# Layer 3's attention: the rotation of keys ends on VectorE three steps later, the gathered rows are summed a step sooner, ScalarE copies one unit's probabilities in each batch

**Trace summary.** One profiled execution on the slowest core, in us unless ns is written; L12 is line 12 of the kernel. 1 busy time (PEld: TensorE's weight loads), 2 busy tenths in 40 slices (PEclk: granted clock), 3 DMA queues, 4 the chain that ended last, 5 costly groups with the idle time before them and its releaser, 6 DMA issues. The chain is left out here.

```text
span 1956.0 us, 28224 instructions
## 1 busy us (share of the span) xinstructions
PE 1787.9 (91%) x9401; PEld 1280.2 (65%) x9401; DVE 1121.0 (57%) x3199; ACT 743.3 (38%) x1713; POOL 275.9 (14%) x291
## 2 busy tenths in 40 slices
PE   6999898989999799999978799999889998999789
PEld 4666554656676557888857578887645555565565
DVE  5788785656777653232248582102346677666666
ACT  5656654355555311111136313221144443344421
POOL 2100301121110220000061130000121112011114
PEclk9999899989999999999989899999989999999899
DMA  7653303221111233455354666335221112001263
GB/s 235 173 188 101 108 1 106 78 71 27 44 39 49 90 106 113 156 170 167 116 175 152 234 227 237 126 111 172 66 75 41 41 41 60 24 24 36 85 198 114
DMA packets 171310, 213.99 MB, mean 109 GB/s; under 512 B 17177, under 2 KB 137634, under 8 KB 171042
## 3 DMA queue, kind: packets, MB, share of 16 engines
q1 hardware_dynamic: 160114, 184.63, 29.7%
q0 software_dynamic: 10496, 27.28, 4.4%
q10 hardware_dynamic: 560, 0.27, 0.0%
HBM read 149.99 MB, written 57.93 MB: 106 GB/s over the span
## 5 line engine op out<-in xcount | busy, mean ns | idle before, releaser
L1309 PEld LDWEIGHTS a_t<-kept_ident,a_probs 128*128 128x128 f32 x1280 | 141.7, 144 | 103.2 <-issue 70.7
L1293 PE MATMUL a_s<-a_kT,a_qT 32*128 32x256 f32 (+2 forms) x1024 | 183.1, 465 | 20.4 <-ACT a_probs L1450 9.8
L1309 PE MATMUL a_t<-kept_ident,a_probs 128*128 128x128 f32 x1280 | 181.9, 285 | 21.4 <-DVE a_probsT L1692 17.6
L1326 PE MATMUL a_o_bank<-a_probsT,a_v 128*64 128x256 f32 (+1 forms) x1280 | 170.0, 396 | 15.7 <-ACT a_o_raw L1480 11.6
L1692 DVE COPY a_probsT<-a_t 128x512 f32<-128x512 f32 x280 | 179.2, 680 | 1.9 <-PE a_t L1309 1.8
L758 POOL DMA_INDIRECT slots_in<-f_xn,f_slot x88 | 85.6, 973 | 414.1 <-DVE f_slot L535 390.3
L2854 PE MATMUL r_bank<-r_w,r_hT 128*128 x624 | 139.3, 379 | 1.0 <-DVE r_hT L2998 1.0
L1293 PEld LDWEIGHTS a_s<-a_kT,a_qT 32*128 32x128 f32 (+1 forms) x1024 | 87.5, 187 | 75.8 <-issue 38.1
L2854 PEld LDWEIGHTS r_bank<-r_w,r_hT 128*128 128x128 f32 x624 | 118.4, 190 | 22.8 <-issue 7.5
L1444 ACT ACTIVATE a_probs<-a_s,a_negmax 128x512 f32<-128x512 f32 x128 | 86.7, 682 | 119.9 <-DVE a_negmax L1674 119.5
L1454 ACT ACTIVATE a_probs<-a_s,a_negmax 128x256 f32<-128x256 f32 x256 | 102.0, 473 | 78.1 <-DVE a_negmax L1678 77.8
(11 more groups left out here) (397 smaller groups left out, 3156.6 us busy)
## 6 DMA issues: line engine op xcount, KB each, us to landing
r_firsts<-in_f_w SPq DMA_DIRECT2D x27, 1024.0 KB, 5.2
r_firsts<-in_f_w SPq DMA_DIRECT2D x46, 512.0 KB, 4.4
slots_in<-a_zeros SPq DMA_DIRECT2D x8, 2048.0 KB, 13.8
half_in<-a_zeros SPq DMA_DIRECT2D x8, 1024.0 KB, 10.2
a_share_of<-shares_out SPq DMA_DIRECT2D x32, 256.0 KB, 3.9
r_w<-in_f_w SPq DMA_DIRECT2D x8, 1024.0 KB, 5.9
r_xg<-slots_in SPq DMA_DIRECT2D x28, 256.0 KB, 3.1
slots_out<-r_y SPq DMA_DIRECT2D x28, 256.0 KB, 2.2
```

What stands on the lines that cost most here:

```text
L1293: last = nc.tensor.matmul(out, qT[rows, e % 2, m, c, t * P:(t + 1) * P], kT[rows, e % 2, c, :], start=True, stop=True)
L1309: last = nc.tensor.transpose(bank[:, n * P:(n + 1) * P], src, ident[:, :])
L1326: last = nc.tensor.matmul(o_bank[g * R:(g + 1) * R, 0:SEQ], v[:, e % 2, kt, h, :], probsT[:, half, i, kt, :], start=(kt == 0), stop=(kt == ...
```

**Starting point.**

| what | us |
|---|---|
| median of three runs | 1953.58 |
| the profiled execution's own time | 1957.75 |
| its span | 1956.0 |
| TensorE busy | 1787.9 (91%) |
| VectorE busy | 1121.0 (57%) |
| ScalarE busy | 743.3 (38%) |
| GpSimd busy | 275.9 (14%) |
| attention of layer 3, about | 1410 to 1860 |
| mean granted clock of TensorE | 0.965 of full |

**Task.**

```python
x = x + tanh(g_xattn[i]) * attention_i(layernorm(x), ctx)
x = x + tanh(g_ffn[i]) * experts_i(layernorm(x))
```

```python
q = (ln @ Wq) * scale
k = concat([rope_rotate_k(xn @ Wk), ln @ Wk])   # 256 context keys, 256 latent keys
v = concat([xn @ Wv, ln @ Wv])
out = softmax(q @ k.T) @ v
return out @ Wo
```

**Change tried.**

1. `newest_x` moves from step 1 to step 0 in layer 3 (X_AT is 3 there; in layer 1 it is 2, and nothing moves). `x_ask` stays in step 1. With `newest_x` GpSimd's gathers for two batches further move to step 0.
2. `ON_ACT` gets unit 0 of batches 1 to 7: its two turned banks are copied by ScalarE in step 2, not by VectorE.
3. The additions of the rotation are VectorE's, for batches 1 to 7, in step 4 (`TURN_AT`), behind the output rows and ahead of `extra`. Those of batch 0 stay on GpSimd, in the opening.

```diff
@@ -876,7 +876,8 @@
         if head is not None:
-            extra[start + X_AT - 2] += [("newest_x", e, 0), ("x_ask", e, 0)]
+            extra[start + X_AT - (3 if X_AT > 2 else 2)].append(("newest_x", e, 0))
+            extra[start + X_AT - 2].append(("x_ask", e, 0))
         extra[start + X_AT - 1].append(("norm_x", e, 0))
...
@@ -885,7 +886,8 @@
     COUNT_LAG = 2
-    ON_ACT = set()
+    ON_ACT = {e * NU + U_OF["rope"] + 1 - LAG_T for e in range(1, BATCH)} if cfg.rope else set()
+    TURN_AT = U_OF["rope"] + 3 if cfg.rope else None
...
@@ -1162,10 +1164,10 @@
         @block.gpsimd
         def _(pool):
-            def rotate(e):
+            def rotate_first():
                 for j in range(NC_ // 2):
-                    pool.wait_ge(rope_moved[j], 16 * (P // half) * (e + 1))
-                    nc.gpsimd.tensor_tensor(kT[:, e % 2, 2 * j:2 * j + 2, 0:SEQ], k_cos[:, j, :, :], k_turn[:, j, :, :],
+                    pool.wait_ge(rope_moved[j], 16 * (P // half))
+                    nc.gpsimd.tensor_tensor(kT[:, 0, 2 * j:2 * j + 2, 0:SEQ], k_cos[:, j, :, :], k_turn[:, j, :, :],
                                             ALU.add).then_inc(rope_done, 1)
...
@@ -1185,8 +1187,6 @@
-                if cfg.rope and u == U_OF["rope"] and b + 1 < BATCH:
-                    rotate(b + 1)
                 for kind, e, n in extra[s]:
...
@@ -1568,6 +1568,12 @@
+            def rotate(e):
+                for j in range(NC_ // 2):
+                    dve.wait_ge(rope_moved[j], 16 * (P // half) * (e + 1))
+                    nc.vector.tensor_tensor(kT[:, e % 2, 2 * j:2 * j + 2, 0:SEQ], k_cos[:, j, :, :], k_turn[:, j, :, :],
+                                            ALU.add).then_inc(rope_done, 1)
...
@@ -1705,6 +1711,8 @@
+                if cfg.rope and u == TURN_AT and b + 1 < BATCH:
+                    rotate(b + 1)
                 for kind, e, n in extra[s]:
```

More of the change, by code:

```diff
@@ L1179, in _ @@
             if cfg.rope:
-                rotate(0)
+                rotate_first()
             kept.clear_retired()
```

**After the run.** Faster: a run takes 1.0% less time than it did.

The changed kernel takes 1939.11 us in the median of five runs (1935.37 to 1941.7). The kernel before, run five times beside it, takes 1957.75 (1952.74 to 1961.71). The ratio is 0.990, with a 95% interval of 0.988 to 0.991: faster by about 1%. The forecast was 1933.0 with a range of 1924 to 1944. The profiled execution of the changed kernel took 1941.7 us, with a span of 1940.0.

A forecast was written before the change was run, and what follows sets the result against it. TensorE sets the pace, losing time at step 3's wait and to its clock behind it. Waits 16.6, clock 9.4, batch 0 1.0, less 0.4, 2.8 and 3.2, give 20.6 us: 1933.0 from the median 1953.58, range 1924 to 1944.

The forecast's parts named there:

- The waits of step 3: Layer 3 attention, batches 1 to 6: TensorE's waits for turned banks and x go, 13.5 and 3.1 us.
- what held the question: Norm's question on VectorE, held by GpSimd's additions: 1.0 us in batch 2, 2.35 in batches 4 and 6; then 0.17 throughout.
- The departure noted in the prediction: Trace against the skill's port rule: VectorE did not get in between GpSimd's two additions of 1.26 us.
- the rotation on VectorE is hidden: Step 4: two additions, 1.3 us a batch, hidden by 0.7 us; 9 us at most if the cover goes.
- the copies on ScalarE: Step 2, batches 1 to 7: two copies of 0.59 us leave VectorE; TensorE finds both banks copied by over 2 us.
- batches 4 and 6: Step 1: sum ahead of the slot count charged 2.8 us of waits for both, and 3.2 for clock falls.
- batch 0: No ScalarE copies there: gains 1.0 us, keeps a wait of about 1.8 and its fall of the clock.
- The clock's term: Batches 2 to 6: clock falls behind step 3's wait go, (3.4 + 4 x 1.7) x 0.93, given as 9.4 us.
- Rival (a): Only the waits come back, not the clock: 14.4 us less some 2 for small waits, 1941; chance 0.14.
- (b): Rival: the clock also holds in batches 0, 4 and 6: 27 us, 1926.5; chance 0.12.
- (c): Rival: step 3's wait stays and is ScalarE's, its copies late; within 3 us of 1953; chance 0.05.
- (d): Rival: wait moves to step 1's second rotary product and grows, if the sum takes 2.76 us; 1960; chance 0.04.

The follow-up runs named there:

- first pair: First profiled executions of the kernel before and the changed kernel; stage 422.0 and 397.8 us, whole times 1957.75 and 1941.7 us.
- second pair: Both kernels run and traced once more, unchanged: medians 1957.42 us (before) and 1938.51 us (changed), ratios 0.999 and 0.990.
- The first experiment: Changed kernel with the rotation's additions back on GpSimd in step 1; 1944.48 us, ratio 0.993 to the kernel before.
- both repairs: Changed kernel plus ScalarE copying batch 0's unit 0, slot count ahead of the sum, two routing gate choices split, extra ScalarE copies; 1929.65 us, ratio 0.986.

**Why the prediction was right, and where it was off.**

**Right: the place and its cause.** The waits of step 3 in batches 1 to 6 are gone. Batches 1 and 2 have the clock at 1.00, and batch 2 takes 48.17 us where about 48.5 was expected. That each of the two moves matters, the waits and the stage of the parts alone and of the parts left out show. The terms of the sum, put to the batches they stand in, against what the two pairs of traces gave (us shorter):

| | to b1 | b1 | b2 | b3 | b4 | b5 | b6 | b7 to end | all |
|---|---|---|---|---|---|---|---|---|---|
| the sum | 1.0 | 1.8 | 5.5 | 3.7 | 1.9 | 5.1 | 1.7 | 0 | 20.7 |
| first pair | 2.2 | 2.0 | 5.5 | 4.0 | 2.0 | 5.4 | 3.3 | -0.2 | 24.2 |
| second pair | 2.3 | 2.2 | 3.5 | 2.7 | 3.2 | 5.4 | 2.5 | 0.1 | 22.0 |

The close fit of batches 2 and 3 in the first pair is in part luck: the sum took its waits and its clock from that very trace of before, and in the other trace of the same kernel the same batches had less to lose.

**Right: what held the question.** With GpSimd's additions gone it takes 0.17 us in the median and 0.24 at most, also where the question stands as late as before (rotation alone: 0.17). The waits then fall by the time of the hold, batch by batch, as the table of that experiment shows. The first experiment shows the hold on the next operation that meets them: 1.76 us instead of 0.74. The Trainium skill, SBUF — State Buffer, "Who interferes with whom", names `tensor_scalar` among the operations that can take the shared port pair, and says that the other engine then blocks for the whole of an instruction; these rows agree. The departure noted in the prediction stands, since the additions of before kept one operation from VectorE over both of them.

**Right: the rotation on VectorE is hidden.** Forecast 0.61 to 0.70 us each, measured 0.685; the maxima of step 5 in batch 1 end at 1520.49 and the scores of step 6 begin at 1522.39. Done twice it costs nothing that can be measured in the whole time.

**Wrong in its reason: the copies on ScalarE.** The step by which TensorE "finds both banks copied by over 2 us" and "both waits of step 3 go" gave ScalarE's copies a part in it. Its times came true (the copies end at 1546.87 and the turn begins at 1549.51), but not as the cause. Without them both waits go just as well; alone, they leave 15.9 us of waits of 20.4, most of them on ScalarE. The maxima and the question had to come sooner, and the other two moves did that.

**Mis-sized, with a cause for the fall that the runs don't bear out: batches 4 and 6.** The sum charged 1.4 us of wait for the slot count in each, and 1.6 for a fall of the clock that this wait would bring on. The wait is there, 1.17 us, where the fall is missing. But where the fall comes, it has begun before a wait for the count could: in the first trace after, the scores at 1636.01 are slow already. And it comes in batch 4 as well where the sum is left in step 1 and nothing waits for the count (rotation alone, copies alone, sum late). Stretch behind the wait of 2.94 us, rotation alone:

```profile
1638.00:1646.00 8.00, 7.60 (x31) 5.71 (x33) 5.08 (x14) 4.83 (x12) 5.21 (x6) 0.79 0.20 72
```

So a fall can stand behind the wait for ScalarE by itself, as the expectation of the kernel with the sum late had it, and a fall gives the count its time. Over batches 4 and 6 of all traces with the long wait the clock fell there in 10 of 14 cases with the sum in step 0 and in 4 of 10 with the sum in step 1; whether the sum's place makes it likelier is open. An estimate of the price takes the kernel with both repairs, where neither stands, for comparison (48.13 us in batch 4, 48.93 in batch 6): the wait alone costs 49.52 - 48.13 = 1.4 us, the fall 50.83 - 48.13 = 2.7 in batch 4, and 50.34 - 48.93 = 1.4 in batch 6. That makes about 4.1 us in the first trace after and 2.9 in the second, where 6.0 were charged. Batch 6 has a fall in both traces; in the first:

```profile
1737.00:1745.00 8.00, 7.08 (x28) 4.90 (x29) 7.54 (x19) 5.36 (x12) 2.88 (x3) 0.79 0.09 33
```

**Mis-sized: batch 0.** It gained 2.2 us, not 1.0: its wait is 1.6 us instead of 3.1 and the clock behind it 0.79 instead of 0.57, where the sum left the fall as it was:

```profile
1457.91 0.63 PE L1309 MATMUL a_t<-kept_ident,a_probs 128*128 128x128 f32 x4 [1.61 <-DVE a_probsT L1698]
...
1459.00:1467.00 8.00, 6.90 (x35) 4.10 (x36) 6.37 (x11) 4.18 (x11) 0.00 (x0) 0.79 0.65 212
```

**Small terms.** The rotary products charged with 0.1 us in four batches wait for nothing there; the one new wait of 0.42 us stands in batch 0, at the turns of step 2. The clock's term has a slip of 0.1: (3.4 + 4 x 1.7) x 0.93 is 9.5, not 9.4. VectorE's wait for the shares was put at 0.1 us; it is 0.72 in batch 2 and 2.12 in batch 1, and no wait of TensorE follows from it:

```profile
1554.64 1.22 DVE L1631 TENSOR_TENSOR a_o_raw<-a_o_raw,a_share_of 128x1024 f32<-128x1024 f32 x1 [0.72 <-DMA a_share_of<-shares_out]
```

**The end.** The sum was 20.6 us. The stage gave 24.2 in the first pair of traces and 418.8 - 396.8 = 22.0 in the second, the medians 18.6 and the ratio 20.4. The stage gave more than forecast mostly by the two terms mis-sized, 1.2 us in batch 0 and 1.9 or 3.1 in batches 4 and 6; in the second pair the smaller gains of batches 2 and 3 stand against them. Of the 6.1 us between 1933.0 and 1939.11, 4.2 are not the change's: I took them off because the profiled execution stood above the median of three runs, and over five runs the median of before is 1957.75, that execution's own time. The other 2.0 are 20.6 less 18.6. That the base of three runs stood low and not high was chance, and the range was wide enough for it. What takes the 2 to 6 us between the stage and the whole is open: the clock lost ahead of the stage was 40.8 and 45.9 us in the traces of the kernel before and 51.4 and 45.9 in those of the kernel after, which differ as much among themselves as between the kernels. Rival (a), only the waits come back, has a time, 1941, that the median meets better than the forecast's; from the base of 1957.75 it would be 1945, and the forecast 1937. Its mechanism falls nevertheless, with a loss of 6.8 and 3.4 us of clock against 13.6 and 11.9. (b) would need the clock to hold in batches 0, 4 and 6, which both traces exclude, the second by batches 0 and 6. TensorE has no wait for ScalarE in step 3 (c), and none in step 1 of batches 1, 2, 3 and 5 (d). The sum of 2.76 us from which (d) took its condition was itself held by one of GpSimd's additions, as the rotation alone shows; in that kernel and in the changed one each of these sums takes 1.7 to 1.8 us.

**What to carry to other kernels.**

Where a small operation takes many times its usual duration, look at what ends in the same instant on another engine; here moving that engine's work by three steps was worth as much as giving it to an engine that does it nearly twice as fast. Before a wait is credited to one of several edits, leave that edit out: one of the three here brought nothing beside the others, and the other two shared one gain. And when a wait of the engine that sets the pace goes, price what the clock does behind it as a second term, with both of its ends.

**What the runs showed of the hardware that was not expected.**

GpSimd's additions hold even a VectorE operation on 128x2 numbers, which then takes 2.52 us; but output rows that read a PSUM bank took their 0.48 us beside them. The normalization of 128x256, which is usually 0.4 us, took up to 2.04 us where it met them (line 238 of the kernel without the rotation; ns min/median/max):

```profile
L238 DVE TENSOR_SCALAR a_xn<-kept_x,a_moments,a_rstd x64: 397/408/2035, 12.5 to 1758.4; 128x256 f32<-128x256 f32 x64
```

TensorE's clock does not follow from the length of the wait alone. In two executions of the kernel before it fell behind waits of 1.18 and 1.53 us and not behind 1.38 and 1.61, and in batch 4 of the changed kernel it fell once behind 2.93 us and once not. A fall can also take the place of the next wait, as the two traces of the changed kernel show; so in such a place the prices of the wait and of the fall can't simply be added.
